# First batch of a fused rotate–attend–feed-forward kernel: bias loads reordered, GpSimd's sines held back, batch 1's statistics and hats at later units

## The chip, the cores and the metric

The kernel runs on one core of a Trainium2 chip. The metric is device time in microseconds (us). A core has five engines with a queue of instructions each: TensorE (PE in the profile, its weight loads PEld), VectorE (DVE), ScalarE (ACT), GpSimd (POOL) and SyncE (SP), which here only issues DMAs. Engines wait for each other on semaphores. An instruction that waits holds up everything behind it in its own queue.

## The reference

Four batches of 512 tokens with 256 features. All in float32.

```python
x = rotate(x, theta, phi)             # pairs (0,1) by theta[b], (2,3) by phi[b] in each four features
scale, shift = split(silu(sin_emb(timestep)) @ W_ada + b_ada)
x = layernorm(x) * (1 + scale) + shift
q, k, v = x @ Wq + bq, x @ Wk + bk, x @ Wv + bv          # 16 heads of 16
s = q @ k.T / 4 + bias                                   # bias: (4, 16, 512, 512)
s = where(mask, -inf, s)                                 # mask: (4, 1, 512, 512)
x = x + softmax(s) @ v @ Wo + bo
h = layernorm(x) * g2 + beta2
out = x + gelu(h @ W1 + b1) @ W2 + b2                    # gelu(x) = x * sigmoid(1.702 x)
```

## The kernel before

**Units.** Attention of a batch is cut into 64 units (`unit(u)`): block `u // 8`, head `j` of a group of four, and one of two query tiles of a half, so a unit is a 128 x 512 tile of scores. Two units of one head share half of a bias load: a load (chunk) `c` brings the bias of four units in two halves of 512 KB into one of five slots of `ring`. Per unit TensorE makes the scores (`qk`, line 1024), VectorE adds the bias from `ring` and takes the row minimum of the negated sum (`sum_max`, line 1375), ScalarE exponentiates (`exp`, line 806), TensorE transposes (`turn`, line 1039), and ScalarE or VectorE copies the transposed probabilities (`copy_probs`, lines 815 and 1385; VectorE takes units 1, 4 and 6 of each eight). Once per block TensorE multiplies eight units with V (`pv`, line 1051).

**Masks.** A unit's mask is added by TensorE as a further matmul (line 1029), or by GpSimd into `ring` before VectorE reads it (`mask_bias`, line 563). In batch 0 the units of blocks 0 and 1 are all TensorE's, and unit 16 is the first of GpSimd's. ScalarE turns the raw mask into `mask_add` (`masks`, line 746); batches 2 and 3 are done at units 17 and 21 of batch 0.

**Order.** Every engine runs the same loop over units, written out by hand: `LEAD` lets TensorE make the scores of unit `u + 2` in its step `u`, before the transpose of unit `u - 2`. `ACT_LAG` and `DVE_LAG` set after how many units the copies follow. Three banks of scores exist, so TensorE makes the scores of unit `u` only when the sum of unit `u - 3` is done. Side work is put at fixed units by tables such as `HAT_AT` or `STAT_AT`, and on GpSimd and SyncE at fixed chunks.

**Before the loop.** Batch 0 is rotated by ScalarE and VectorE, normalised, transposed and projected. Each projected q or k is split into three bfloat16 parts: a cast, the cast of what is left (`qk_rest`), and the second remainder (`second_rest`, line 451: VectorE's in batch 0, GpSimd's later). SyncE stores the parts to `term_rows` (`store_half`, `store_parts`) and loads them back stacked (`stack`) as operands of `qk`. SyncE's queue is one list of DMAs and waits in program order.

**Batches 1 to 3.** GpSimd makes the sine half of their rotation (`turn_sines`, line 589, into a buffer that lies over V; `rotate`, line 604, adds it to X). VectorE takes the statistics (`statistics`), ScalarE a first root (`deviations`), GpSimd refines it and makes `low_mean` (`low_means`), ScalarE normalises tile by tile (`hat`, line 802), and GpSimd multiplies the scale in (`scale_x`, line 569) and adds the shift (`shift_x`, line 575). Then TensorE transposes the batch (`turn_rows`, table `TURN_AT`) and projects it (`query_or_key`, `values`) between the units of the batch before.

**Shared memory.** The raw x of all batches lies over `probs`, so no probabilities may be written over a batch whose sines aren't made: ScalarE and VectorE wait for `sin_part`. The sines lie over V, so V is cleared (lines 654 and 656) after the last rotation, and ScalarE copies `V_next` into it at unit 9 (line 859).

GpSimd's order for the first units is the part that the change runs into, in this loop over chunks:

```python
                    if c < LOADS:
                        mask_load(b, c)
                    ...
                    if b == 0 and c == STEP_AT:
                        low_means(2 * NT, TILES, 3)
                    ...
                    if b == 0 and c == SCALE_AT:
                        scale_x(1)
                    if b == 0 and c == SHIFT_AT:
                        shift_x(1)
```

with `SCALE_AT, SHIFT_AT = 2, 3`; chunk 4 holds unit 16.

Of the kernel before, what the change touches and what calls it, by code (L numbers as in the profile page):

```python
# [18 lines left out]
B, S, D, H, DH, F = 4, 512, 256, 16, 16, 1024  # L19
P = 128  # L20
NT = S // P
# [8 lines left out]
RING = 5  # L30
# [3 lines left out]
LEAD = 2  # L34
KEEP_ON = [8, 3, 3, 5]
HAT_AT, MASKS_AT = [2, 3, 4, 5], [17, 21]
STAT_AT = [[9, 11], [25, 27]]
ROOT_AT, STEP_AT, SCALES_AT = 28, 8, 2
# [37 lines left out]
TURN_AT = [[13, 17], [11, 20], [11, 20]]  # L76
# [10 lines left out]
ACT_LAG, DVE_LAG = 3, 4  # L87
# [3 lines left out]
CAST_AT, REST_AT, CAST2_AT, REST2_AT = 1, 3, 5, 12  # L91
# [26 lines left out]
def rotate_then_attend_then_feed_forward(nc, x, theta, phi, timestep, bias, mask, w_ada, b_ada, wq, bq, wk, bk,  # L118
                                         wv, bv, wo, bo, w1, b1, w2, b2, g2, beta2, const, out):
    with ExitStack() as ctx:  # L120
# [334 lines left out]
        def _(sp):  # L455
# [33 lines left out]
            for c in range(2):  # L489
                load_bias(0, c, first=True)  # L490
            store_half(sp, 0, stored_first)
            stack(sp, 0, 0, first=True)
            load_bias(0, 2, first=True)
            store_half(sp, 1, stored[0])
            load_bias(0, 3, first=True)
# [6 lines left out]
            load_bias(0, 5)  # L502
            store_parts(sp, 0, 1)
            sp.dma_start(w_o[:, :, :], wo.rearrange("(c p) n -> p c n", p=P)).then_inc(rows_in, 16)
# [4 lines left out]
            def batch(b, last):  # L509
                for c in range(RING, LOADS + RING):  # L510
                    if b == 0 and c == RING:
                        continue
                    if c < LOADS:
                        load_bias(b, c)
                    elif not last:
                        load_bias(b + 1, c - LOADS)
                    if c == STACK2_AT[0]:
                        stack(sp, b, 2)
                    if c == STACK2_AT[1]:
                        stack(sp, b, 3)  # L520
                    if not last and c == STACK_AT:
                        stack(sp, b + 1, 0)
                    if not last and c in STORE_AT:
                        store_parts(sp, b + 1, STORE_AT.index(c))
                if not last:
                    stack(sp, b + 1, 1)
# [21 lines left out]
        def _(pool):  # L548
# [97 lines left out]
            pool.wait_ge(w_split, 3)  # L646
            for b in (1, 2):
                turn_sines(b)
                rotate(b)
            turn_sines(3)  # L650
            low_means(NT, 2 * NT, 2)
            rotate(3)
# [7 lines left out]
            def batch(b, last):  # L660
                for c in range(2, LOADS + 2):
# [18 lines left out]
                    if c == ROW_AT:  # L680
                        if b == 0:
                            pool.wait_ge(rows_in, 16 * 5)
                        add_bo(b)
# [37 lines left out]
        def _(act):  # L721
# [70 lines left out]
            deviations(NT, 2 * NT, 2)  # L792
# [36 lines left out]
            def batch(b, first, last):  # L829
                for u in range(UNITS):  # L830
                    exp(b, u)
                    if first and u == ACT_LAG:
                        act.wait_ge(sin_part, 4 * (B - 1))
# [10 lines left out]
                    if first and u in MASKS_AT:  # L844
                        lo = 2 * NT + NT * MASKS_AT.index(u)
                        masks(2, lo, lo + NT)
                    if first and u == ROOT_AT:
                        deviations(2 * NT, TILES, 3)
# [336 lines left out]
        def _(dve):  # L1185
# [162 lines left out]
            statistics(1)  # L1348

# [74 lines left out]
            def batch(b, first, last):  # L1424
                for u in range(UNITS):
# [5 lines left out]
                    for n, at in enumerate(STAT_AT):  # L1431
                        if first and u in at:
                            i = at.index(u)
                            statistics(2 + n, range(NT // 2 * i, NT // 2 * i + NT // 2))
                    if first and u == DVE_LAG - 1:
                        dve.wait_ge(sin_part, 4 * (B - 1))
                        dve.wait_ge(cos_part, 2 * B)
                    if u >= DVE_LAG:
                        copy_probs(b, u - DVE_LAG)
                    elif not first:  # L1440
                        copy_probs(b - 1, UNITS + u - DVE_LAG)
# [110 lines left out]
```

## Time and profile before

| | |
|---|---|
| median of 3 runs | 445.19 us (443.4 to 447.9) |
| profiled execution | 445.73 us, span in the trace 443.9 us |
| TensorE busy | 425.5 us, 96% of the span |
| VectorE busy | 345.0 us, 78% |
| ScalarE busy | 350.5 us, 79% |
| GpSimd busy | 282.6 us, 64% |
| DMA | 102.56 MB, mean 231 GB/s |

The span runs from the first to the last instruction in the trace; 1.8 us of the profiled execution lie around it. Times in the trace are counted from the span's start. A timeline row has start, duration, engine, line, operation, output and inputs, and a count where several equal instructions in a row were merged; in brackets stands the idle time ahead of it and what ended it. A duration is longer than the step to the next start where instructions overlap in the pipeline. The first 33 us are the preparation of batch 0, attention runs to about 345 us, then comes the feed-forward.

### The profile page before, as it was taken

What the parts mean: (1) busy time and instruction counts of PE and PEld (TensorE: products, weight loads), DVE (VectorE), ACT (ScalarE), POOL (GpSimd) and SP (SyncE); (2) the same over time, 40 slices, a digit from 0 to 9 for tenths busy, and PEclk for the clock granted to TensorE, in tenths of its full rate; (3) what the DMA queues carried; (4) which work ended last, traced back from release to release, by engine and by line L of the source; (5) the groups of instructions that cost most, each with busy time, mean ns of one, the idle gap of its engine ahead of it and who ended that gap; (6) DMA issues with size and microseconds to landing.
All of it is one profiled execution on the core that took longest, in us unless ns stands there. A gap on an engine that the chain in (4) does not pass through costs nothing.

```text
span 443.9 us, 9859 instructions
## 1 busy us (share of the span) xinstructions
PE 425.5 (96%) x3296; PEld 321.8 (72%) x3296; DVE 345.0 (78%) x956; ACT 350.5 (79%) x610; POOL 282.6 (64%) x180
## 2 busy tenths in 40 slices
PE   7798988999999999999999999999999999999997
PEld 5474655777777777777777777776777878878885
DVE  6888859889888988988898898889897682636352
ACT  3589887999987999988898998989998483618170
POOL 0299526999859979985988797699993710020000
PEclk9699999999999999999999999999999999999999
DMA  6969999999999799999979999998913001010101
GB/s 200 335 176 320 315 330 312 299 374 331 389 280 273 279 309 336 296 356 295 257 263 317 327 296 361 329 311 258 352 65 108 1 0 47 1 48 0 47 2 47
DMA packets 71478, 102.56 MB, mean 231 GB/s; under 512 B 4742, under 2 KB 38022, under 8 KB 71430
## 3 DMA queue, kind: packets, MB, share of 16 engines
q1 hardware_dynamic: 71426, 101.96, 74.1%
q8 instruction: 26, 0.43, 0.4%
q14 instruction: 22, 0.18, 0.1%
q10 hardware_dynamic: 4, 0.00, 0.0%
HBM read 87.26 MB, written 14.68 MB: 230 GB/s over the span
## 4 chain that ended last, share of the span: by engine, by line
PE 75%; ACT 7%; DVE 5%; issue 4%; DVEq 0%; ACTq 0%
PE bank_t L1039 21%; PE bank_c L1051 13%; PE bank_s L1024 11%; PE bank_t L1145 6%; PE bank_m L955 4%; PE bank_m L1080 3%; PE bank_c L1161 3%; ACT scores L806 3%; PE bank_m L1161 3%; PE bank_s L1029 2%; PE bank_m L965 2%; PE bank_s L1145 2%; ACT probs L815 1%; PE bank_m L1163 1%; PE bank_c L1163 1%
## 5 line engine op out<-in xcount | busy, mean ns | idle before, releaser
L563 POOL TENSOR_TENSOR ring<-ring,mask_add 128x1024 f32<-128x1024 f32 x92 | 195.1, 2152 | 37.0 <-DMA ring<-in_fside_Bx16xSxS 36.9
L1375 DVE CUSTOM_DVE_ANT_0 scores<-bank_s,ring 128x512 f32<-128x512 f32 x256 | 170.5, 684 | 36.8 <-PE bank_s L1024 21.6
L806 ACT ACTIVATE scores<-scores,row_low 128x512 f32<-128x512 f32 x256 | 178.4, 726 | 13.4 <-DVE row_low L1375 12.9
L1039 PE MATMUL bank_t<-cst,scores 128*128 128x128 f32 x1024 | 154.0, 273 | 4.4 <-ACT probs L815 3.7
L1039 PEld LDWEIGHTS bank_t<-cst,scores 128*128 128x128 f32 x1024 | 126.4, 141 | 38.0 <-ACT scores L806 8.2
L1024 PE MATMUL bank_s<-stack_k,stack_q 96*128 96x512 bf16 x256 | 98.1, 383 | 2.9 <-DVE row_low L1375 2.7
L815 ACT ACTIVATE probs<-bank_t 128x512 f32<-128x512 f32 x160 | 95.1, 595 | 6.1 <-PE bank_t L1039 5.6
L1385 DVE COPY probs<-bank_t 128x512 f32<-128x512 f32 x96 | 65.9, 686 | 0.6 <-PE bank_t L1039 0.6
L1051 PE MATMUL bank_c<-probs,V 128*32 128x256 f32 x1024 | 61.9, 382 | 0.4 <-issue 0.4
L1051 PEld LDWEIGHTS bank_c<-probs,V 128*32 128x32 f32 x1024 | 30.2, 109 | 22.1 <-issue 5.6
L891 ACT ACTIVATE g_now<-bank_t,b_col 128x512 f32<-128x512 f32 x24 | 16.5, 689 | 37.5 <-PE bank_t L1145 35.5
L1498 DVE TENSOR_TENSOR gT_parts<-g_now,gT_parts 128x512 fp32r<-128x512 f32 x32 | 23.7, 757 | 22.2 <-ACT gT_parts L882 22.1
L1024 PEld LDWEIGHTS bank_s<-stack_k,stack_q 96*128 96x128 bf16 x256 | 24.9, 97 | 21.3 <-DVE row_low L1375 13.4
L707 POOL TENSOR_TENSOR X<-X,b_row 128x1024 f32<-128x1024 f32 x4 | 10.1, 2532 | 40.9 <-DVE V_next L1357 33.8
L1145 PE MATMUL bank_t<-hT_parts,w_parts 128*128 128x512 f32 x144 | 34.8, 393 | 0.0
L1145 PEld LDWEIGHTS bank_t<-hT_parts,w_parts 128*128 128x128 f32 x144 | 26.7, 188 | 5.5
L1029 PE MATMUL bank_s<-mask_add,ident_half 128*128 128x512 bf16 x72 | 27.3, 380 | 0.0
L1161 PE MATMUL bank_c<-w_parts,gT_parts 128*128 128x512 f32 x64 | 23.8, 409 | 1.4 <-DVE o_sb L1493 1.4
L1161 PE MATMUL bank_m<-w_parts,gT_parts 128*128 128x512 f32 x64 | 22.8, 395 | 0.0
L1375 DVE DVE_READ_ACCUMULATOR2_ANT row_low<- 128x1 f32 x256 | 21.3, 83 | 0.0
L451 POOL TENSOR_TENSOR parts<-qk_rest,parts 128x512 bf16<-128x512 f32 x12 | 14.1, 1172 | 9.4 <-ACT parts L778 9.4
L882 ACT ACTIVATE gT_parts<-g_now 128x512 fp32r<-128x512 f32 x32 | 19.5, 624 | 0.0
(163 smaller groups left out, 573.5 us busy)
## 6 DMA issues: line engine op xcount, KB each, us to landing
ring<-in_fside_Bx16xSxS SPq DMA_DIRECT2D x128, 512.0 KB, 8.4
stack_q<-term_rows SPq DMA_DIRECT2D x15, 384.0 KB, 7.7
stack_k<-term_rows SPq DMA_DIRECT2D x15, 384.0 KB, 9.7
term_rows<-parts SPq DMA_DIRECT2D x14, 384.0 KB, 6.9
term_rows<-parts SPq DMA_DIRECT2D x14, 256.0 KB, 6.8
term_rows<-parts SPq DMA_DIRECT2D x18, 128.0 KB, 6.2
probs<-in_x SPq DMA_DIRECT2D x4, 512.0 KB, 8.1
w_raw<-in_L_cond_W SPq DMA_DIRECT2D x2, 1024.0 KB, 6.5
```

The lines of the kernel that those rows point to most:

```text
L563: pool.tensor_tensor(src, src, mask_add[:, bass.ds(b * NT + q, 2), :], ALU.add).then_inc(masked, 1)
L806: act.activation(scores[:, u % NSC, :], scores[:, u % NSC, :], ACT.Exp, scale=-1.0, bias=row_low[:, u % NSC:u % NSC + 1]).then_inc(exped, 1)
L815: act.activation(probs_of(u), t_bank(b, u)[:, :].rearrange("p (k q) -> p k q", k=NT), ACT.Copy)\
L1024: mm = pe.matmul(s_bank(b, u)[:, :], stack_q[:, g % 2, j, P * q:P * q + P], stack_k[:, g % 2, j, :], start=True, stop=not on_pe(b, u))
L1029: mm = pe.matmul(s_bank(b, u)[:, :], ident_half[:, :], mask, start=False, stop=True)
L1039: mm = pe.transpose(t_bank(b, u)[:, P * k:P * k + P], scores[:, u % NSC, P * k:P * k + P], ident)
L1051: mm = pe.matmul(bank_ctx[VW * j:VW * j + VW, :], V[:, k, 4 * (blk // 2) + j, :], probs[:, blk % 2, j, k, :], start=(k == 0), stop=(k == N ...
L1145: mm = pe.matmul(ff_bank(f)[:, :], w1_parts[:, i, c, P * f:P * f + P], hT_parts[:, j, c, :], start=(c == 0 and n == 0), stop=(c == NC - 1 ...
L1161: pe.matmul(bank[:, :], gT_parts[:, 0, f, P * t:P * t + P], w2_parts[:, f, :, :].rearrange("p i d -> p (i d)"), start=(f == 0), stop=False)
L1375: dve.tensor_tensor_reduce(out=scores[:, u % NSC, :], in0=s_bank(b, u)[:, :], in1=ring[:, slot_of(b, c), u % 4 // 2, u % 2, :], scale=-1.0 ...
L1385: dve.tensor_copy(probs_of(u), t_bank(b, u)[:, :].rearrange("p (k q) -> p k q", k=NT)).then_inc(copied_dve, 1)
L1498: dve.tensor_tensor(gT_parts[:, 1, f, :], g_now[:, f % 4, :], gT_parts[:, 0, f, :], ALU.subtract)\
```

## The change

- SyncE: the load of chunk 2 goes ahead of the first stores, chunks 3 and 4 move up likewise, chunks 6 and 7 move out of the loop to before and behind `store_parts(0, 1)`. The third stack of batch 0 follows chunk 8 instead of 7.
- GpSimd: it waits for VectorE's second remainder to be done (`rest2` at 2) before its first sine. Rotation of batch 3 goes ahead of the refined root of batch 1. In batch 0 the output bias is added at chunk 9 instead of 7. Its own remainders, in every batch, move from 12 units behind the projection to 16.
- VectorE: the statistics of batch 1 move from ahead of the loop to units 2 and 3, and the scale and shift of batch 1 from unit 2 to 4. It waits for the sines in two steps instead of once.
- ScalarE: the root of batch 1 moves from ahead of the loop to unit 5, its hats from units 2 to 5 to units 8, 10, 11 and 12, and it waits for the sines in three steps.
- TensorE: the transposes of batch 1 move from units 13 and 17 to 17 and 20.

```diff
+FIRST_LOADS = 8
-HAT_AT, MASKS_AT = [2, 3, 4, 5], [17, 21]
-STAT_AT = [[9, 11], [25, 27]]
-ROOT_AT, STEP_AT, SCALES_AT = 28, 8, 2
+HAT_AT, MASKS_AT = [8, 10, 11, 12], [17, 21]
+STAT_AT = [[2, 3], [9, 11], [25, 27]]
+ROOT_AT, STEP_AT, SCALES_AT, ROOT1_AT = 28, 8, 4, 5
-TURN_AT = [[13, 17], [11, 20], [11, 20]]
+TURN_AT = [[17, 20], [11, 20], [11, 20]]
-CAST_AT, REST_AT, CAST2_AT, REST2_AT = 1, 3, 5, 12
+CAST_AT, REST_AT, CAST2_AT, REST2_AT = 1, 3, 5, 16
@@ sync
-            for c in range(2):
+            for c in range(3):
                 load_bias(0, c, first=True)
             store_half(sp, 0, stored_first)
             stack(sp, 0, 0, first=True)
-            load_bias(0, 2, first=True)
+            load_bias(0, 3, first=True)
             store_half(sp, 1, stored[0])
-            load_bias(0, 3, first=True)
             load_bias(0, 4, first=True)
...
             load_bias(0, 5)
+            load_bias(0, 6)
             store_parts(sp, 0, 1)
+            load_bias(0, 7)
...
-                    if b == 0 and c == RING:
+                    if b == 0 and c < FIRST_LOADS:
                         continue
...
-                    if c == STACK2_AT[0]:
+                    if c == (STACK2_AT[0] if b > 0 else FIRST_LOADS):
                         stack(sp, b, 2)
@@ gpsimd
             pool.wait_ge(w_split, 3)
+            pool.wait_ge(rest2, 2)
             for b in (1, 2):
                 turn_sines(b)
                 rotate(b)
             turn_sines(3)
+            rotate(3)
             low_means(NT, 2 * NT, 2)
-            rotate(3)
...
-                    if c == ROW_AT:
+                    if c == (ROW_AT if b > 0 else FIRST_LOADS + 1):
@@ scalar
             masks(1, NT, 2 * NT)
-            deviations(NT, 2 * NT, 2)
...
-                    if first and u == ACT_LAG:
-                        act.wait_ge(sin_part, 4 * (B - 1))
+                    if first and u - ACT_LAG in (2, 4, 6):
+                        act.wait_ge(sin_part, 2 * (u - ACT_LAG))
...
+                    if first and u == ROOT1_AT:
+                        deviations(NT, 2 * NT, 2)
@@ vector
-            statistics(1)
...
-                            statistics(2 + n, range(NT // 2 * i, NT // 2 * i + NT // 2))
+                            statistics(1 + n, range(NT // 2 * i, NT // 2 * i + NT // 2))
                     if first and u == DVE_LAG - 1:
-                        dve.wait_ge(sin_part, 4 * (B - 1))
                         dve.wait_ge(cos_part, 2 * B)
+                    if first and u - DVE_LAG in (4, 6):
+                        dve.wait_ge(sin_part, 2 * (u - DVE_LAG))
```

## Rows read from the trace of the kernel before

**Rows 1.** Stage table: us; each engine's busy us (instructions); granted clock, DMA share, GB/s

```profile
130.00:200.00 70.00, 69.72 (x639) 51.87 (x638) 61.87 (x177) 63.73 (x116) 62.74 (x32) 1.00 0.99 311
```

**Rows 2.** Timeline of VectorE in batch 0

```profile
25.27 2.09 DVE L451 TENSOR_TENSOR parts<-qk_rest,parts 128x512 bf16<-128x512 f32 x2
...
31.74 1.39 DVE L1247 BATCH_NORM_STATS2 stats<-X 128x6 f32<-128x256 f32 x4
33.05 0.35 DVE L1250 BATCH_NORM_AGGREGATE meanvar<-stats 128x2 f32<-128x6 f32 x4
...
52.49 0.68 DVE L1375 CUSTOM_DVE_ANT_0 scores<-bank_s,ring 128x512 f32<-128x512 f32 x1
...
66.61 0.69 DVE L1375 CUSTOM_DVE_ANT_0 scores<-bank_s,ring 128x512 f32<-128x512 f32 x1 [4.06 <-issue]
...
106.76 0.69 DVE L1375 CUSTOM_DVE_ANT_0 scores<-bank_s,ring 128x512 f32<-128x512 f32 x1
```

**Rows 3.** Timeline of GpSimd in batch 0

```profile
19.21 0.73 POOL L589 TENSOR_TENSOR V<-probs,sincos 128x256 f32<-128x256 f32 x1 [15.67 <-DVE w_v_parts L1338]
...
25.60 1.22 POOL L589 TENSOR_TENSOR V<-probs,minus 128x256 f32<-128x256 f32 x1
...
42.10 0.22 POOL L656 MEMSET V<- 128x64 f32 x1
42.48 2.38 POOL L569 TENSOR_TENSOR X<-X,row_scale_soon 128x1024 f32<-128x1024 f32 x1 [0.17 <-ACT X L802]
...
47.28 2.14 POOL L563 TENSOR_TENSOR ring<-ring,mask_add 128x1024 f32<-128x1024 f32 x1
...
64.34 2.14 POOL L563 TENSOR_TENSOR ring<-ring,mask_add 128x1024 f32<-128x1024 f32 x1 [7.95 <-DMA ring<-in_fside_Bx16xSxS]
...
104.20 12.71 POOL L563 TENSOR_TENSOR ring<-ring,mask_add 128x1024 f32<-128x1024 f32 x6
```

**Rows 4.** Timeline of SyncE: issue of a bias load

```profile
57.57 2.18 SPq L482 DMA_DIRECT2D ring<-in_fside_Bx16xSxS  x4
```

**Rows 5.** VectorE's remainders of line 451: ns min/median/max, first and last start

```profile
L451 DVE TENSOR_TENSOR parts<-qk_rest,parts x4: 693/1060/1219, 25.3 to 29.4; 128x512 bf16<-128x512 f32 x4
```

**Rows 6.** Timeline of ScalarE in batch 0

```profile
41.74 0.60 ACT L802 ACTIVATE X<-X,low_mean,rstd 128x256 f32<-128x256 f32 x1
42.23 0.72 ACT L806 ACTIVATE scores<-scores,row_low 128x512 f32<-128x512 f32 x1
...
45.64 1.06 ACT L859 ACTIVATE V<-V_next 128x1024 f32<-128x1024 f32 x1
46.59 0.72 ACT L806 ACTIVATE scores<-scores,row_low 128x512 f32<-128x512 f32 x1
47.20 0.59 ACT L815 ACTIVATE probs<-bank_t 128x512 f32<-128x512 f32 x1
47.68 0.73 ACT L806 ACTIVATE scores<-scores,row_low 128x512 f32<-128x512 f32 x1
...
55.65 1.89 ACT L746 ACTIVATE mask_add<-qk_rest 128x2048 bf16<-128x2048 uint8 x1
...
67.35 0.72 ACT L806 ACTIVATE scores<-scores,row_low 128x512 f32<-128x512 f32 x1 [2.13 <-DVE row_low L1375]
```

**Rows 7.** Timeline of TensorE

```profile
13.86 0.47 PE L998 MATMUL bank_c<-cst,X 128*128 128x128 f32 x1 [2.27 <-DVE X L1289]
...
71.39 0.39 PE L965 MATMUL bank_m<-w_v_parts,xT_high 128*128 128x256 f32 x1
...
73.88 1.93 PE L1051 MATMUL bank_c<-probs,V 128*32 128x256 f32 x32
```

**Rows 8.** Stage table in steps of 2 us, columns as in rows 1

```profile
14.00:16.00 2.00, 1.79 (x7) 0.89 (x8) 2.00 (x6) 2.00 (x6) 0.00 (x0) 0.50 1.09 368
...
66.00:68.00 2.00, 0.67 (x3) 0.11 (x2) 1.39 (x4) 0.65 (x2) 1.08 (x2) 1.00 1.13 248
```

**Rows 9.** Costliest groups of the page: busy us, mean ns, idle before and releaser

```profile
L451 POOL TENSOR_TENSOR parts<-qk_rest,parts 128x512 bf16<-128x512 f32 x12 | 14.1, 1172 | 9.4 <-ACT parts L778 9.4
```

## The prediction

> **What bounds the kernel now.** I read the busy shares and slices of the page first, then busy time by stage, then the timeline of each engine over the first 110 us. The stage table says where nothing can be won: from 130 to 200 us TensorE is busy 69.72 of 70 us, and the later attention stages read alike [rows 1]. Room exists only in batch 0. On VectorE's timeline the reader should count the line-1375 sums: they are units 0, 1, 2 and so on. Unit 16 starts at 52.49, unit 24 only at 66.61 after 4.06 us of idle time [rows 2]. The reason stands on GpSimd's timeline: the mask addition of unit 24 began at 64.34, after 7.95 us of waiting for its bias load [rows 3], and SyncE had issued that load (chunk 6) at 57.57 [rows 4], behind the stores of the term rows and five weight loads. This is the hole that the earlier loads aim at.
>
> **The change part by part.**
> *Loads.* Chunk 6 now follows chunk 5 on SyncE's queue, ahead of six stores and five loads, so GpSimd's 7.95 us wait goes, and VectorE's 4.06 us with it if nothing else holds unit 24. Chunk 2 goes ahead of the first stores, on which the first scores wait. Its cost there: zero if the stores do not queue behind it, up to 3.4 us if all of it lies ahead (1.05 MB at the 311 GB/s of [rows 1]). I take 0.3, nearer to zero, because chunk 2 goes out well before the first store is made; it ends up hidden, see below. Units 32 on need the third stack, now one chunk later in the queue; by my count of the queue it lands some 10 us before it is used, so nothing.
>
> *GpSimd behind the second remainder.* VectorE's first two remainders took 2.09 us beside GpSimd's sines and end at 27.36 [rows 2]; the quickest of the four took 0.693 [rows 5]. Alone they save about 0.6 us and end at 26.75, which frees the first stores by as much. The price is on GpSimd: its first sine moves from 19.21 [rows 3] to 26.85 (0.1 us after its release), 7.6 us later, and everything to the clearing of V follows in its queue. In the kernel before that stretch runs from 19.21 to 42.32, where the last memset ends: 23.1 us [rows 3]. In it two pairs of remainders disturb GpSimd; a disturbed operation takes 1.22 instead of 0.73 [rows 3], two for each pair, so a pair costs about 1.0. One pair is now undisturbed: 22.1 us. V is clear at 26.85 + 22.1 = 49.0, and the column of row means, 2.1 us of memsets and hand-over earlier, is there at 46.9.
>
> *ScalarE.* At unit 8 it makes the first hat of batch 1 and waits for that column until 46.9; at unit 9 it copies V_next into V and waits for the cleared V until 49.0. That copy started at 45.64 before [rows 6], so this is 3.4 us of delay. It is also the cover for the small terms: the statistics of batch 1, 1.39 + 0.35 us that ran ahead of the loop [rows 2], now delay VectorE's early units by 1.8 us, the later scores cost 0.3, and neither reaches 49.0. Without that cover they would cost 2.1.
> From start to start an exponential holds ScalarE for 0.61 us, a copy of probabilities 0.48, a hat 0.49, the copy of V 0.95; a mask conversion is 1.89 busy, 1.8 from start to start [rows 6]. From 49.05: V copy to 50.0; exp 10, copy 7, hat, exp 11, copy 8, hat, exp 12 (3 x 0.61 + 2 x 0.48 + 2 x 0.49 = 3.8) to 53.8; the last hat to 54.4.
>
> *The new wait.* GpSimd's queue is fixed: scaling of batch 1, shifting of batch 1, then the mask of unit 16. Scaling needs all four hats, which stood at units 2 to 5 and now end at unit 12. Hat to scaling takes 0.1 us, scaling and shifting 4.80 (42.48 to 47.28), the mask 2.14 [rows 3]: unit 16's bias is ready at 54.4 + 7.1 = 61.5, and its sum starts at 61.6 where it started at 52.49 [rows 2]. Behind it on VectorE are all later sums, and TensorE may go only three scores ahead. It still has the transposes up to unit 14 (last hat, exp 13, copy 10, exp 14, the transpose: 2.7 us after 53.8), so it stands still from 56.5 to 62.2, about 5.7 us. GpSimd's late start sets the place of that stop, not its length.
>
> *From unit 16 to 24.* The exponential of unit 16 starts at 62.35 (0.74 after its sum, as 67.35 follows 66.61 [rows 2, 6]). ScalarE then has eight exponentials, five copies, two mask conversions and one copy of the context (some 0.3, an estimate from the 0.48 of the copy that is twice as wide) ahead of the exponential of unit 24: 4.9 + 2.4 + 3.6 + 0.3 = 11.2 us, hence 73.5 against 67.35 [rows 6]. Unit 25 is exponentiated by 75.2 (two exponentials, one copy) and transposed by 75.7; then comes the value projection, and 2.5 us after its start the third product with V, as from 71.39 to 73.88 [rows 7]: 78.2 against 73.88. That is the first term, 4.3 us: 6.15 later at unit 24, less 1.85 because TensorE's projection no longer follows a hole. From there TensorE is the bound, before and after, and the shift stays to the end.
>
> *The clock.* TensorE stood idle 2.27 us ahead of 13.86 [rows 7], and in the stretch 14 to 16 its granted clock reads 0.50, the lower of its two levels; in 66 to 68, where 1.33 us are idle, it reads 1.00 [rows 8]. 5.7 us is well over the longer of these, so I expect the lower level behind it. Price: nothing if ScalarE's 11.2 us cover it, 3.0 if half of some 6 us at that level is lost; I take 1.2, nearer to the cover, since ScalarE is the slower engine in these units, but not nothing, since a product with V stands right there.
> The Trainium skill, TensorE: Matmul & The Clock Gate, section HAM oscillation — how this bites in real kernels, says that a wait for data between stretches of matmuls throttles the clock again, and that the next stretch begins cold. By that rule the sum has the 1.2; by the row of 66 to 68 alone it would have none.
>
> *Later.* GpSimd's remainders move one chunk later in every batch, and the addition of the output bias moves from chunk 7 to 9 in batch 0. In the later batches GpSimd reached the remainders early and waited 9.4 us in total for ScalarE's half of them [rows 9], so I cost that at nothing; for batch 0 see the third rival.
>
> **Sum.** 4.3 + 1.2 = 5.5 us on the profiled execution's 445.73 gives 451.2. The median of the runs, 445.19, lies 0.54 lower, so I forecast 450.7.
>
> **The rivals.**
> 1. *The stop without the clock.* All as above, but the clock stays at the upper level or ScalarE covers it: 445.2 + 4.3 = 449.5. For it: the row of 66 to 68. Against: the idle stretch is 2.5 times the one ahead of 13.86.
> 2. *An earlier stop.* If GpSimd's stretch were much shorter than 22.1 us, ScalarE would set unit 12: before, exp 11 started at 47.68 [rows 6] and exp 12 ended near 49.4; say 50.0. Unit 16 then starts 3.8 us sooner, at 57.8, and the hole removed at unit 24 nearly pays for it: 445.2 + 0.5, or + 1.7 with the clock, say 446.3. Against: in that stretch only the disturbed operations show slack.
> 3. *GpSimd falls behind in the middle of batch 0.* The six masks from 104.20 [rows 3] take 2.1 us each; the first is unit 56's, done at 106.3 where its sum starts at 106.76 [rows 2], a margin of 0.4. The bias addition (the shape of the scaling, 2.4) moves from a hole to behind the root of batches 2 and 3, so 2.0 more is lost; the first stores of batch 1, whose remainder comes a chunk later, push the next stack the same way: 452.7.
> 4. *Faster.* The mask of unit 16 is not last, because the hats are made before the others get there; then the 4.06 us at unit 24 [rows 2] come back, less the 1.85 of projection in its shadow, with 0.6 of the earlier stores: about 442.4. It decides at a mask ready before 53. Against: 7.1 us of GpSimd's queue follow the last hat. That the change misses its aim is here too: if the stores queue behind chunk 2, the 0.6 is gone.
>
> **How the numbers follow.** Forecast 0.50, rivals 0.20, 0.14, 0.11 and 0.05 in order. The range takes in rivals 1 to 3; with 3.0 instead of 1.2 for the clock the forecast is 452.5, with some of rival 3 on it 454.0. So 446.0 to 454.0. A difference of 1% (4.45 us) is about what a measurement tells from none; slower by more begins at 449.6. Forecast and rival 3 lie above, rival 1 just under with the half of its spread: slower 0.57, within 1% 0.38, faster 0.05.
>
> **What would show it.** Right: GpSimd's first sine near 26.9, the clearing of V ending near 49.0 with ScalarE's copy of V right behind it, the scaling of batch 1 near 54.5, the sum of unit 16 near 61.6, TensorE idle about 5.7 us ahead of it and a granted clock of 0.50 after; no DMA wait at unit 24; the third product with V between 78 and 81. Wrong: a sum of unit 16 before 57, or a shift made up after 80, where I see no idle time to make it up from.

## The result and the profile after

The changed kernel takes 451.67 us (median of 4 runs, 450.8 to 452.68) against 445.83 for the kernel before beside it: ratio 1.0137, 95% interval 1.0089 to 1.0185. It is slower by 5.84 us where 5.5 was forecast (450.7). Measured once more beside the last experiments it took 452.45 against 446.34, ratio 1.0126 (1.0086 to 1.0167).

The profiled execution took 452.3 us, 450.5 in its span. VectorE's timeline answers to [rows 2]:

```profile
23.65 0.68 DVE L452 TENSOR_TENSOR parts<-qk_rest,parts 128x512 bf16<-128x512 f32 x1
24.50 0.69 DVE L452 TENSOR_TENSOR parts<-qk_rest,parts 128x512 bf16<-128x512 f32 x1 [0.17 <-ACT parts L781]
...
26.62 1.94 DVE L452 TENSOR_TENSOR parts<-qk_rest,parts 128x512 bf16<-128x512 f32 x2
...
60.62 0.69 DVE L1377 CUSTOM_DVE_ANT_0 scores<-bank_s,ring 128x512 f32<-128x512 f32 x1 [6.44 <-issue]
...
71.26 0.68 DVE L1377 CUSTOM_DVE_ANT_0 scores<-bank_s,ring 128x512 f32<-128x512 f32 x1
```

The first two remainders run undisturbed, unit 16's sum starts 8.13 us later than before (60.62), and unit 24's sum (71.26) has no wait ahead of it any more, yet starts 4.65 us later. GpSimd's timeline, against [rows 3], shows what stands ahead of unit 16:

```profile
25.43 0.74 POOL L591 TENSOR_TENSOR V<-probs,sincos 128x256 f32<-128x256 f32 x1 [21.87 <-DVE parts L452]
...
43.98 0.20 POOL L618 TENSOR_SCALAR root_rest<-meanvar 128x4 f32<-128x4 f32 x1 [0.46 <-ACT sd L740]
...
47.74 0.20 POOL L659 MEMSET V<- 128x64 f32 x1
53.59 2.39 POOL L571 TENSOR_TENSOR X<-X,row_scale_soon 128x1024 f32<-128x1024 f32 x1 [5.64 <-ACT X L804]
...
58.37 6.30 POOL L565 TENSOR_TENSOR ring<-ring,mask_add 128x1024 f32<-128x1024 f32 x3
```

Sines from the second remainder on, V clear at 47.94, a wait of 5.64 us for the last hat, scaling, shift, and only then the mask of unit 16. Line 618 is worth a second look: for 0.46 us GpSimd waited there not for its own late start but for ScalarE's root. TensorE's timeline, against [rows 7], shows the stop, the third product with V, and two waits for a stack that the timeline of the kernel before does not show:

```profile
34.39 0.56 PE L1028 MATMUL bank_s<-stack_k,stack_q 96*128 96x512 bf16 x1 [3.17 <-DMA stack_k<-term_rows]
...
61.38 0.39 PE L1028 MATMUL bank_s<-stack_k,stack_q 96*128 96x512 bf16 x1 [4.75 <-DVE row_low L1377]
...
71.39 0.50 PE L959 MATMUL bank_m<-xT_high,w_qk_parts 128*128 128x512 f32 x1
...
78.63 1.93 PE L1055 MATMUL bank_c<-probs,V 128*32 128x256 f32 x32
...
120.87 0.38 PE L1028 MATMUL bank_s<-stack_k,stack_q 96*128 96x512 bf16 x1 [1.74 <-DMA stack_k<-term_rows]
```

The stages of 2 us (us; TensorE's busy time; granted clock, DMA share, GB/s), to be held against [rows 8]:

```profile
14.00:16.00 2.00, 1.74 (x7) 0.50 1.09 364
16.00:18.00 2.00, 2.00 (x6) 0.65 1.16 322
18.00:20.00 2.00, 2.00 (x12) 1.00 1.09 361
...
60.00:62.00 2.00, 0.62 (x2) 0.94 1.06 401
62.00:64.00 2.00, 2.00 (x10) 0.50 0.98 320
64.00:66.00 2.00, 2.00 (x12) 0.71 0.92 332
66.00:68.00 2.00, 2.00 (x28) 1.00 1.11 253
```

Two things are to be seen. The clock was at its lower level behind the stop, as forecast. And at the start it was back at 1.00 by 18 us, while in the profile of before the stages up to 20 us read 0.50: this execution had its first remainder 1.56 us sooner than another of the same kernel (i, below), so that is not the change's doing. Starts must therefore be compared between executions that began alike.

Starts of five sums, read off VectorE's timelines (us from the span's start). The time of the profiled execution and the ratio to the kernel before (all its runs) stand at the right:

| kernel | unit 0 | unit 16 | unit 24 | batch 1, unit 0 | last | profiled | ratio |
|---|---|---|---|---|---|---|---|
| before | 34.00 | 52.49 | 66.61 | 114.64 | 336.11 | 445.73 | |
| changed | 35.41 | 60.62 | 71.26 | 121.28 | 342.81 | 452.30 | 1.0137 |
| i, changed again | 34.05 | 61.87 | 73.36 | 121.52 | 343.03 | 452.67 | 1.0126 |
| a, remainders back | 35.04 | 60.42 | 71.29 | 120.22 | 341.69 | 451.20 | 1.0154 |
| b, mask first | 34.86 | 54.28 | 66.33 | 114.46 | 335.93 | 445.49 | 1.0058 |
| c, chunk 2 back | 34.17 | 62.01 | 73.64 | 121.72 | 343.24 | 452.84 | 1.0148 |
| d, early loads alone | 33.37 | 53.49 | 63.52 | 116.58 | 338.06 | 447.63 | 1.0019 |
| e, no wait | 35.36 | 60.39 | 71.51 | 119.58 | 341.07 | 450.77 | 1.0099 |
| f, late remainders alone | 32.64 | 52.09 | 64.82 | 112.85 | 334.32 | 443.87 | 1.0015 |
| g, work behind the stop | 34.32 | 61.15 | 73.76 | 121.84 | 343.33 | 452.95 | 1.0223 |
| h, d with the stack kept | 32.84 | 52.27 | 62.28 | 111.38 | 332.86 | 442.55 | 0.9957 |
| j, late hats alone | 34.55 | 57.61 | 68.25 | 116.33 | 337.82 | 447.23 | 1.0034 |
| k, work inside the stop | 33.76 | 61.40 | 72.04 | 120.18 | 341.81 | 451.34 | 1.0104 |
| l, stack sooner | 34.81 | 60.71 | 71.76 | 119.88 | 342.31 | 452.03 | 1.0115 |

### The profile page after: what moved, and what is told of

It is laid out like the page before. It is cut to its first block, busy times and chain, and to the rows that moved or that the text cites. A ratio compares the mean times of both kernels' runs of the same rounds, so it can differ in the third digit from the quotient of the medians.

```text
span 450.5 us, 9833 instructions
## 1 busy us (share of the span) xinstructions
PE 424.9 (94%) x3267; PEld 322.7 (72%) x3296; DVE 344.5 (76%) x956; ACT 351.1 (78%) x610; POOL 280.9 (62%) x180
## 4 chain that ended last, share of the span: by engine, by line
PE 68%; ACT 11%; DVE 8%; issue 7%; DMA 5%; POOL 1%; SPq 0%; ACTq 0%; DVEq 0%
PE bank_t L1043 18%; PE bank_c L1055 10%; PE bank_s L1028 9%; PE bank_t L1149 6%; ACT scores L808 5%; PE bank_m L959 4%; DMA stack_k<-term_rows 4%; PE bank_m L1084 3%; PE bank_c L1165 3%; PE bank_m L1165 2%; ACT probs L817 2%; PE bank_m L969 2%; PE bank_s L1149 2%; PE bank_s L1033 2%; PE bank_m L1167 1%
## 5 line engine op out<-in xcount | busy, mean ns | idle before, releaser
L1028 PE MATMUL bank_s<-stack_k,stack_q 96*128 96x512 bf16 x256 | 99.4, 388 | 10.7 <-DVE row_low L1377 5.4
L1055 PEld LDWEIGHTS bank_c<-probs,V 128*32 128x32 f32 x1024 | 30.2, 109 | 22.1 <-issue 5.8
L1501 DVE TENSOR_TENSOR gT_parts<-g_now,gT_parts 128x512 fp32r<-128x512 f32 x32 | 23.8, 758 | 22.2 <-ACT gT_parts L886 22.1
L591 POOL TENSOR_TENSOR V<-probs,sincos 128x256 f32<-128x256 f32 x6 | 4.9, 821 | 21.9 <-DVE parts L452 21.9
```

The costliest lines, as they stand in the source:

```text
L1028: mm = pe.matmul(s_bank(b, u)[:, :], stack_q[:, g % 2, j, P * q:P * q + P], stack_k[:, g % 2, j, :], start=True, stop=not on_pe(b, u))
L1055: mm = pe.matmul(bank_ctx[VW * j:VW * j + VW, :], V[:, k, 4 * (blk // 2) + j, :], probs[:, blk % 2, j, k, :], start=(k == 0), stop=(k == N ...
L1501: dve.tensor_tensor(gT_parts[:, 1, f, :], g_now[:, f % 4, :], gT_parts[:, 0, f, :], ALU.subtract)\
```

## The experiments

**a. The later remainders undone**

```diff
-CAST_AT, REST_AT, CAST2_AT, REST2_AT = 1, 3, 5, 16
+CAST_AT, REST_AT, CAST2_AT, REST2_AT = 1, 3, 5, 12
```

> The changed kernel with GpSimd's remainders back at 12 units behind the projection, all else as changed. Theory: the changed kernel loses 4.75 us at unit 16 and a further 1.9 us where batch 1 begins, because the later remainder lets SyncE stand, the DMA engines run dry and the next stack lands late. Then the shift of the sums against the kernel before stays 4.7 us from batch 0 into batch 1, TensorE has no wait for the stack there, and the time is 1.9 us under the changed kernel's 451.7: 449.8. Rival: the late stack comes from loads and stores that are late in any case by the shift of batch 0; then the step at batch 1 stays and the time is 451.7.

Measured: 451.78 us, ratio 1.0154 (1.0107 to 1.0202). The wait for the first stack of batch 1 is gone, but GpSimd loses time sooner. Its timeline near unit 56:

```profile
109.32 1.17 POOL L452 TENSOR_TENSOR parts<-qk_rest,parts 128x512 bf16<-128x512 f32 x1
110.45 6.34 POOL L565 TENSOR_TENSOR ring<-ring,mask_add 128x1024 f32<-128x1024 f32 x3
```

A remainder stands ahead of unit 56's mask, which ends near 112.6; the sum starts at 112.72, its shift against the kernel before growing from 4.7 to 5.96. That is the place of rival 3, and it opens where the remainders are *not* moved. No gain from undoing them.

**b. The mask of unit 16 ahead of scaling and shifting**

```diff
-SCALE_AT, SHIFT_AT = 2, 3
+SCALE_AT, SHIFT_AT = 4, 4
```

> The changed kernel with scaling and shifting of batch 1 behind GpSimd's mask of unit 16 instead of ahead of it (both at chunk 4). Theory: the stop at unit 16 is the order of GpSimd's queue; the sum of unit 16 starts near 54.5 instead of 60.6, TensorE has no idle stretch above 2 us there and no stretch at the lower clock, and 3 to 4.7 us come back: 447.0 to 448.7, with the loss at batch 1 still in it. Rival: GpSimd's late start is what costs, whatever its order; the wait moves to unit 20 or to the transposes of batch 1 and the time stays within 1 us of 451.7.

Measured: 447.36 us, ratio 1.0058 (1.0026 to 1.0090). GpSimd makes the mask as soon as V is clear and waits for the hats behind it:

```profile
47.88 0.20 POOL L659 MEMSET V<- 128x64 f32 x1
47.98 2.13 POOL L565 TENSOR_TENSOR ring<-ring,mask_add 128x1024 f32<-128x1024 f32 x1
53.66 2.38 POOL L571 TENSOR_TENSOR X<-X,row_scale_soon 128x1024 f32<-128x1024 f32 x1 [3.55 <-ACT X L804]
```

Unit 16's sum starts at 54.28 and TensorE's long stop is gone; 0.8 of the 1.4% go with it. The profiled execution (445.49) is one of the quicker of twelve and has a shift of minus 0.28 us at unit 24, so what the 0.6% is that stays, the profile does not show. The queue order on GpSimd behind late hats is the greater part of the loss.

**c. Chunk 2 back behind the first stores**

```diff
-            for c in range(3):
+            for c in range(2):
                 load_bias(0, c, first=True)
             store_half(sp, 0, stored_first)
             stack(sp, 0, 0, first=True)
-            load_bias(0, 3, first=True)
+            load_bias(0, 2, first=True)
             store_half(sp, 1, stored[0])
+            load_bias(0, 3, first=True)
             load_bias(0, 4, first=True)
```

> The changed kernel with chunk 2 back behind the first stores (chunks 3 and 4 too), all else as changed. Theory: the first stores no longer queue behind it, the first sum moves from 35.4 to about 33, TensorE's 3.2 us of waiting for the first stack go, but V is cleared at the same 48, so the sum of unit 16 stays within 0.6 us and the time within 1 us of 451.7. Rival: the slow start is a term of the loss: 1.4 to 2.5 us come back, 449.2 to 450.3.

Measured: 451.77 us, ratio 1.0148 (1.0105 to 1.0190): the same as the changed kernel. This execution and that of i both had their lower clock up to 20 us; unit 0's sum starts at 34.17 here and at 34.05 with chunk 2 in front, unit 16's at 62.01 and 61.87. Chunk 2's place costs next to nothing there. In the execution that began sooner the stack came no sooner, and TensorE waited the 3.17 us for it.

**d. The early loads of chunks 6 and 7 alone**, in the kernel before, the third stack behind chunk 8 as in the change

```diff
+FIRST_LOADS = 8
             load_bias(0, 5)
+            load_bias(0, 6)
             store_parts(sp, 0, 1)
+            load_bias(0, 7)
-                    if b == 0 and c == RING:
+                    if b == 0 and c < FIRST_LOADS:
                         continue
-                    if c == STACK2_AT[0]:
+                    if c == (STACK2_AT[0] if b > 0 else FIRST_LOADS):
                         stack(sp, b, 2)
```

> The kernel before with the loads of chunks 6 and 7 ahead of and behind the second half of the stores and the third stack behind chunk 8, nothing else changed. Theory: GpSimd's 7.95 us wait for chunk 6 and VectorE's 4.06 us at unit 24 go, unit 24 starts at 63 to 64.5 instead of 66.6, and 2 to 3 us are won over the kernel before: 443 to 444 against 445.8. Rival: something else holds units 24 to 32, the stack or ScalarE's mask conversions, and less than 1 us is won.

Measured: 446.66 us, ratio 1.0019 (0.9984 to 1.0054). Unit 24's sum comes 3.09 us sooner, so the hole that the loads aim at is real and goes; but by unit 34 the sums are 1.94 late, for this reason on TensorE's timeline:

```profile
77.31 0.59 PE L1027 MATMUL bank_s<-stack_k,stack_q 96*128 96x512 bf16 x1 [2.90 <-DMA stack_k<-term_rows]
```

The third stack, moved behind chunk 8, is late for unit 32: the rival holds. In the changed kernel the 4.65 us of delay cover it.

**e. GpSimd's wait taken out of the changed kernel**

```diff
-            pool.wait_ge(rest2, 2)
```

> The changed kernel without GpSimd's new wait for the second remainder; all else stays, the late hats among it. What the wait costs. Theory of the prediction (the wait sets the place of TensorE's stop, not its length): the clearing of V and the last hat come some 4 us sooner, so the sum of unit 16 starts near 57 to 59 instead of 60.62, but TensorE still stands 4.2 to 5.3 us ahead of it; the time stays within 1 us of the changed kernel, 450.7 to 452. Rival (place counts, the prediction's second rival): unit 16 sooner means less lost at the end, 447 to 448. The first remainders then take about 2.1 us each again.

Measured: 449.32 us, ratio 1.0099 (1.0062 to 1.0136). GpSimd now starts at 19.05, and still clears V at the old place:

```profile
43.76 0.20 POOL L618 TENSOR_SCALAR root_rest<-meanvar 128x4 f32<-128x4 f32 x1 [5.88 <-ACT sd L739]
...
47.51 0.21 POOL L658 MEMSET V<- 128x64 f32 x1
```

It stands 5.88 us for the root of batch 1, which ScalarE makes at unit 5 from statistics of units 2 and 3. In this execution and in the first profile, which both began quickly, the two late moves end at the same place, and either alone suffices. The time is 0.4% less than the changed kernel's, with intervals that overlap, so the price of the wait is not settled by it. Nor did the first remainders go back to 2.09 us: without the wait they took 0.68 and 0.98. No step at batch 1 here (119.58 is 4.94 late, as unit 24 was).

**f. The later remainders alone**, in the kernel before

```diff
-CAST_AT, REST_AT, CAST2_AT, REST2_AT = 1, 3, 5, 12
+CAST_AT, REST_AT, CAST2_AT, REST2_AT = 1, 3, 5, 16
```

> The kernel before with only the later remainders (REST2_AT 16 instead of 12). Theory: the remainder on GpSimd comes one chunk later in batch 0, SyncE stands longer for it ahead of the stores of batch 1, and the first stack of batch 1 lands after TensorE asks for it: about 1.9 us more, 447.7, with a wait of 1 to 2 us on that stack at the first unit of batch 1 and no shift before unit 40. Rival: the place after unit 56's masks frees GpSimd there as much as the stack loses, 445.8 plus or minus 0.5.

Measured: 444.76 us, ratio 1.0015 (0.9981 to 1.0049), and no wait for the stack: the rival holds, alone they cost nothing that can be told from the noise.

**g. Work for TensorE, placed behind the stop**

```diff
+FILL = 8
-            def qk(b, u):
+            def qk(b, u, signal=None):
+                if isinstance(b, int) and b == 0 and u == 20:
+                    for n in range(FILL):
+                        qk(0, 19, n == FILL - 1)
+                if signal is None:
+                    signal = not (isinstance(b, int) and b == 0 and u == 19)
...
-                mm.then_inc(qk_done, 1)
+                if signal:
+                    mm.then_inc(qk_done, 1)
```

> The changed kernel with TensorE kept at work in its stop ahead of unit 20's scores: it makes unit 19's scores (and its mask) eight more times into the same bank, 16 matmuls, some 3.5 us of the 4.75; the values are the same. It prices the clock alone. Theory of the prediction: the granted clock stays at 1.00 from 60 to 66 us and the sums from unit 24 on come 1.2 us sooner than in the changed kernel (0.8 to 1.6), 450.4. Rival (ScalarE is the slower engine there and covers it): the clock stays up and the sums do not move by more than 0.3, 451.6.

Measured: 454.91 us, ratio 1.0223 (1.0179 to 1.0266): neither theory's result, because the stop stands ahead of unit 19's scores, not of unit 20's, and the repeats came behind it. It prices something else. With some 3.5 us of extra work on TensorE right behind the stop (16 matmuls of 0.22), units 16 to 24 take 12.61 us (61.15 to 73.76) instead of the 10.64 of the changed kernel: TensorE has about 1.5 us to spare there, and past that it is the bound.

**h. Early loads, with the third stack at its old place**, in the kernel before (d's edits, but)

```diff
                     if b == 0 and c < FIRST_LOADS:
+                        if c == STACK2_AT[0]:
+                            stack(sp, b, 2)
                         continue
...
                     if c == STACK2_AT[0]:
                         stack(sp, b, 2)
```

> The kernel before with chunks 6 and 7 loaded ahead as in the change, but the third stack left at its place ahead of chunk 8. Theory: the wait for chunk 6 at unit 24 goes, the stack no longer makes TensorE wait at unit 32, and the 3 us gained at unit 24 stay to the end: 442.8, ratio 0.993. Rivals: GpSimd, 0.4 us ahead of unit 56 in the kernel before, falls behind there by as much as the sums come sooner and gives 1 to 3 us back: 444 to 446; or the stack still lands after unit 32 asks for it: 446.7 as in the run with the stack behind chunk 8.

Measured: 443.17 us against 445.02, ratio 0.9957 (0.9932 to 0.9982): the one version that is faster than the kernel before, by some 1.9 us. TensorE has no wait left from 60 to 82 us. Not all of the 4.33 us at unit 24 are the loads' doing: f began as early (unit 0 at 32.64, here 32.84) and has 1.79 of them without any early load. Against f the loads are worth 2.54 us at unit 24 and 1.46 at the end. At unit 56 0.75 goes again, where GpSimd's timeline is full up to its mask (101.59 + 2.1, the sum at 103.89):

```profile
100.47 1.18 POOL L452 TENSOR_TENSOR parts<-qk_rest,parts 128x512 bf16<-128x512 f32 x1
101.59 4.27 POOL L568 TENSOR_TENSOR ring<-ring,mask_add 128x1024 f32<-128x1024 f32 x2
```

**i. The changed kernel again**

> The changed kernel once more, unchanged, on the chip of the three runs beside it. Is the late first stack of batch 1 (1.74 us of waiting, a shift of 4.75 before it and 6.65 behind it) part of the change, or of one execution? Theory: it belongs to the change, since the loads stop from 96 to 100 us whatever the run; the time is 6 to 6.5 us above the kernel before and the profile shows the shift step from about 4.8 to over 6 at the first unit of batch 1. Rival: the stack lands within a microsecond of TensorE's asking, and whether it is late is a matter of the run, as in the run without GpSimd's wait, whose stores and stack went out at the same places and which showed no step; then 4.5 to 5 us above and no step.

Measured: 452.45 us, ratio 1.0126. This execution began like the profile of before (0.50 up to 20 us), so it is the one to hold the forecast against. GpSimd, then ScalarE, then TensorE, then the stages:

```profile
26.99 0.75 POOL L591 TENSOR_TENSOR V<-probs,sincos 128x256 f32<-128x256 f32 x1 [23.40 <-DVE parts L452]
...
45.23 0.20 POOL L618 TENSOR_SCALAR root_rest<-meanvar 128x4 f32<-128x4 f32 x1
...
49.00 0.20 POOL L659 MEMSET V<- 128x64 f32 x1
54.84 2.39 POOL L571 TENSOR_TENSOR X<-X,row_scale_soon 128x1024 f32<-128x1024 f32 x1 [5.64 <-ACT X L804]
```

```profile
47.23 0.60 ACT L804 ACTIVATE X<-X,low_mean,rstd 128x256 f32<-128x256 f32 x1 [2.39 <-POOL low_mean L630]
...
49.37 1.06 ACT L863 ACTIVATE V<-V_next 128x1024 f32<-128x1024 f32 x1 [0.93 <-POOL V L659]
```

```profile
52.68 2.89 PE L1055 MATMUL bank_c<-probs,V 128*32 128x256 f32 x32
...
62.62 0.61 PE L1028 MATMUL bank_s<-stack_k,stack_q 96*128 96x512 bf16 x1 [3.67 <-DVE row_low L1377]
...
80.69 1.93 PE L1055 MATMUL bank_c<-probs,V 128*32 128x256 f32 x32
```

```profile
52.00:54.00 2.00, 2.00 (x20) 0.50 1.05 385
...
62.00:64.00 2.00, 1.38 (x5) 0.50 0.79 251
64.00:66.00 2.00, 2.00 (x10) 0.50 1.07 356
66.00:68.00 2.00, 2.00 (x10) 0.50 1.12 202
68.00:70.00 2.00, 2.00 (x26) 0.92 1.13 225
```

GpSimd does not wait at line 618 here: ScalarE's root was done at 42.03 (line 740), 3.2 us before GpSimd came to it. ScalarE waits for GpSimd's `low_mean` and for the cleared V, as the prediction had it. And there is a stretch at the lower clock ahead of the stop, too: from 46 to 52 us TensorE was busy for 1.65 us only, with waits of 2.27 and 2.08 us for ScalarE, and the product with V that follows took 2.89 us instead of 1.93.

The stack of batch 1 was in time: the shift there is 6.88, after 6.8 in batch 0. The rival holds on the step, the theory on the time.

**j. The late hats alone**

```diff
-            pool.wait_ge(rest2, 2)
-STAT_AT = [[2, 3], [9, 11], [25, 27]]
+STAT_AT = [[9, 11], [25, 27]]
-                            statistics(1 + n, range(NT // 2 * i, NT // 2 * i + NT // 2))
+                            statistics(2 + n, range(NT // 2 * i, NT // 2 * i + NT // 2))
+            statistics(1)
+            deviations(NT, 2 * NT, 2)
-                    if first and u == ROOT1_AT:
-                        deviations(NT, 2 * NT, 2)
```

> The changed kernel without GpSimd's wait for the second remainder, and with the statistics and the root of batch 1 back ahead of the units; the hats stay at units 8 to 12, the loads and later remainders too. In the run without the wait alone GpSimd stood 5.88 us for the root and V was clear at 47.51, as in the changed kernel: two causes end together. Theory: with both undone V is clear near 42 to 43, ScalarE alone sets unit 12, the last hat ends near 50 to 51, the sum of unit 16 starts near 57 to 58, and TensorE stops for 2 to 3.5 us only: the shift at unit 24 is minus 1 to plus 1.5 and the time 445 to 447.5. Rival (place, not length, as the prediction had it): the stop stays near 4.75 us and the time at 449.5 to 452.

Measured: 447.26 us, ratio 1.0034 (1.0003 to 1.0066). GpSimd, then TensorE:

```profile
42.39 0.21 POOL L658 MEMSET V<- 128x64 f32 x1
50.60 2.38 POOL L571 TENSOR_TENSOR X<-X,row_scale_soon 128x1024 f32<-128x1024 f32 x1 [8.00 <-ACT X L804]
```

```profile
58.37 0.61 PE L1026 MATMUL bank_s<-stack_k,stack_q 96*128 96x512 bf16 x1 [4.74 <-DVE row_low L1377]
```

Each theory had half of it. V is clear at 42.6, ScalarE alone sets the last hat, unit 16's sum starts at 57.61 and the time is that of the theory. But the stop is as long as ever, 4.74 us, which was the rival's. Its length does not price it; its end does, since what follows up to unit 24 takes 10.64 us here and in the changed kernel alike.

**k. Work for TensorE, placed inside the stop**: g's edit with `FILL = 9`, unit 18 repeated ahead of unit 19

> The changed kernel with TensorE kept at work inside its stop: unit 18's scores and mask are made nine more times into the same bank ahead of unit 19's scores, 18 matmuls of 0.22 us, 3.9 of the 4.75 us (in the earlier run the repeats stood one unit too late, behind the stop). It prices the clock alone. Theory of the prediction: the granted clock reads 1.00 through 60 to 68 us and the sums from unit 24 on come 0.8 to 1.6 us sooner than in the changed kernel: 1.2 us off its time. Rival: ScalarE covers the lower clock, nothing moves by more than 0.3.

Measured: 451.26 us, ratio 1.0104 (1.0063 to 1.0145), 1.2 us under the changed kernel beside it, within the noise of both. The stages and TensorE's timeline:

```profile
64.00:66.00 2.00, 1.80 (x12) 1.00 1.05 366
66.00:68.00 2.00, 0.90 (x12) 1.00 1.14 205
```

```profile
67.11 0.63 PE L1050 MATMUL bank_t<-cst,scores 128*128 128x128 f32 x4 [1.31 <-ACT probs L818]
...
79.36 1.93 PE L1062 MATMUL bank_c<-probs,V 128*32 128x256 f32 x32
```

With the clock at 1.00 from 56 us on, units 16 to 24 take 10.64 us and TensorE has 1.31 to spare. In the first profile of the changed kernel, at 0.50 in one whole stage, 0.71 in the next and 1.00 again from 66, they take 10.64 too; in i, at 0.50 in three stages, 11.49; in c 11.63. So the clock costs 0 to 1.0 us, by how many stages it stays down. The Trainium skill, TensorE: Matmul & The Clock Gate, section HAM oscillation — how this bites in real kernels, says that a stretch of matmuls begins cold behind a wait for data. Here it did behind stops of 3.67 and 4.75 us, and behind the one of 2.24 us in g it did not; what it cost was decided by the spare time of the stretch that followed.

**l. The first stack of later batches sooner on SyncE's queue**

```diff
-STORE_AT, STACK_AT, STACK2_AT = [14, 17], 17, [7, 11]
+STORE_AT, STACK_AT, STACK2_AT = [14, 17], 16, [7, 11]
```

> The changed kernel with the first stack of batches 1 to 3 issued one chunk sooner on SyncE's queue (behind chunk 15 instead of behind chunk 0 of the next batch), ahead of about 1 MB of loads. Theory (the step of 1.9 us at batch 1 is the late stack): it lands about 3 us sooner, TensorE does not wait for it, the shift at the first unit of batch 1 stays at 4.7 to 5.0 and the time falls by 1.5 to 1.9 us against the changed kernel beside it. Rivals: SyncE stands for the stores to land before it may issue the stack, and the loads behind it come late, so that GpSimd or VectorE waits for them instead: no gain, or a loss of 1 to 2 us in each of three batches; or the step is no part of the changed kernel here and there is nothing to win.

Measured: 451.48 us, ratio 1.0115 (1.0063 to 1.0168). SyncE, and from the waits of 128 to 165 us (engine and line, what it waited for, us in total, times, longest):

```profile
107.77 0.48 SPq L414 DMA_DIRECT2D stack_k<-term_rows  x1
```

```profile
PE bank_s L1028 <- DMA stack_k<-term_rows: 1.1, 1, 1.1
```

SyncE had to stand for the stores to land and issued the stack at 107.77, hardly sooner than the changed kernel (107.96). There is no step at unit 0 of batch 1, but none is there in i either, the changed kernel beside it: the last rival holds, there was nothing to win. The next stack went out at 125.21 instead of 124.34 and makes TensorE wait at unit 16, by which 0.98 us of shift are lost again (5.24 to 6.22); none of the theories had that.

## Why the prediction came out right, point by point

**The remainders and GpSimd's start: right.** 0.68 and 0.69 us instead of 2.09 for two; with the like start (i) the first sine at 26.99 (26.85 forecast), V clear at 49.2 (49.0), so 22.2 us for the stretch (22.1). The pair that is still beside the sines took 1.94, and two sines near it 1.19 each.

**What sets V: right with the like start, two causes with a quicker one.** In i GpSimd's late start alone sets it, as forecast. The forecast counted the moved statistics as a small term under that cover and gave no price to the root at unit 5, which is made from them. In the first profile, whose unit 8 came 1.85 us later than that of i, the root was the later of the two, by the 0.46 us, and run e shows that there it would hold GpSimd to the same place without the wait. Only j, with both undone, brings V to 42.6. So the cover was thin: 3.2 us in i, less than nothing in the first profile.

**The new wait and unit 16: right.** Scaling at 54.84 (54.5), unit 16's sum at 61.87 (61.6); run b shows that the order on GpSimd's queue is the greater part of it.

**The stop: place right, length too long.** 4.75 and 3.67 us instead of 5.7. The forecast let TensorE end with unit 14's transpose, right behind ScalarE. But from the transpose ahead of the first product with V on TensorE was the slower one: from 50.41 to 56.63 in the first profile it does not wait, so that the stop begins 8.7 us after V is clear, and not 7.5. In i it begins 9.7 us after V is clear, with the last work ahead of it at 58.57, since that stretch was partly at the lower clock.

**From unit 16 to the third product: three sizes wrong, in both directions.** The forecast had 16.6 us (61.6 to 78.2) without the clock; k has 17.96 (61.40 to 79.36). ScalarE's chain from unit 16 to 24 was taken too long (11.15 us from exponential to exponential; 10.64 from sum to sum with the clock up). Behind unit 24 the credit of 1.85 us failed: from its sum to the third product it took 7.27 us before and 7.32 to 7.37 now, credit or no. In the kernel before, TensorE made the projection of batch 1's first side (63.32) while VectorE stood in the hole ahead of unit 24's sum (66.61); without the hole it comes behind that sum (71.39) and takes up the time that was to be credited. Together these are 1.4 us too little. Against them stands the 1.2 for the clock, which cost nothing in the first profile and 0.85 in i.

**Chunk 2: right with the like start.** From the issue of the first stores to that of the first stack SyncE takes 6.5 us wherever chunk 2 stands behind the stores (before, c, d, f and h), 6.9 in i and 9.0 in the first profile. So it costs 0.4 us with the like start (0.3 forecast) and 2.5 with the quicker one. It hides in both: from the clearing of V to the scaling it takes 5.64 us in either.

**The third stack "nothing": right only behind the delay.** In the two profiles it landed 7 and 11 us before TensorE asked for it (10 forecast). In d, which has the early loads without the delay, TensorE asks 7 us sooner than in the first profile and the stack lands 3 us later: 2.9 us too late.

**Later remainders "nothing": open in part.** Alone they cost nothing (f). In the changed kernel the DMAs are without work from 96 to 100 us, a stage in which their share was 1.10 before; the timeline of SyncE and the stages of 4 us in its first profile read:

```profile
99.35 4.94 SPq L445 DMA_DIRECT2D term_rows<-parts  x6
...
107.96 0.81 SPq L414 DMA_DIRECT2D stack_k<-term_rows  x1
```

```profile
92.00:96.00 4.00, 3.94 (x27) 1.00 0.48 181
96.00:100.00 4.00, 4.00 (x27) 1.00 0.00 0
```

SyncE waits ahead of the stores for GpSimd's remainder (98.16 + 1.17), and the loads stand behind it. The stack was then on the way for 12.8 us and came 1.74 us late, another 1.9 of shift; in i it took 10.9 from 110.09 and TensorE asked at 121.11, 0.1 us after it landed. The clause of rival 3 on the next stack names this mechanism, but the forecast itself had it at nothing. Its margin is about zero, so some executions pay it and others not: none of the profiles of i, b, c, e, g, j and k shows the step. That it adds to the median is not shown. Nor is it shown what made the stack slow: in a it went out at the same time (107.94) and landed after 7.3 us. Rival 3's own place, unit 56, did not open: a and h show that the later remainders are what keeps it shut.

**The other rivals, made by hand.** k is rival 1, the stop without the clock: 4.9 us above the kernel before beside it (4.3 forecast). j is rival 2, an earlier stop: unit 16's sum at 57.61 (57.8) and 0.9 us above (1.1). b has rival 4's condition, a mask of unit 16 that is not last, by another way, but is 2.8 us above where that rival had 2.8 below.

**In sum**, 4.75 and 6.8 us at the end of batch 0 in the two profiles, 6.7 and 6.9 at the end, 5.8 and 6.1 by the medians, against 5.5. That 5.5 lies among them is in part luck: the path of i was 1.3 us longer than forecast, that of the first profile 0.75 shorter, and there the late stack, counted at nothing, added 1.9. By ratios, j and b split it: late hats, less what the early loads give back, 0.3%, wait and root on top of them 0.9 to 1.0%; of all of it 0.8% goes where the mask does not stand behind them.

## What to carry to other kernels

Work that is moved behind another engine's step is safe only as long as no queue has something urgent behind the thing that waits for it: here four small hats, moved some units, held one mask, and so TensorE. When two moves end at the same place, undoing one shows nothing; undo both before either is called free. A transfer that is moved later is free only against the timetable in which it was counted: test it with the rest of the change taken away, as the early loads with the third stack kept gained 0.4% where the whole change lost 1.4%.

## What the runs showed of the hardware that was not expected

Behind one and the same wait (2.27 us ahead of 13.9) TensorE's clock came back at different times: in one execution of the changed kernel the stages read 1.00 from 18 us on, in the other 0.50 up to 20. Behind the stops of 4.75 and 3.67 us they read 1.00 from 66 us on, or 0.50 up to 68. At the start this moved the first remainder by 1.56 us (23.65 and 25.21). In f the first remainders came 1.35 us sooner than in the profile of before, and the sums from unit 24 to the end 1.79 us sooner, though its edit alone changes nothing that the times show. So it may well be one source of the spread of the kernel before, 443 to 450 us; with one trace of that kernel it is not shown.

VectorE's remainders took 0.68 us alone and 0.97 each beside GpSimd's sines, which took 1.19 instead of 0.74 there. The Trainium skill, SBUF — State Buffer, section SBUF: two separate sides, says that the two engines lock a shared pair of ports against each other, and that the loser blocks fully. The trace agrees in direction. The excess seen (0.29 and 0.45 us) is less than one whole operation of the other engine, as it would be if each met an operation that had begun before; whether one was blocked fully is not to be seen in these rows.
